# A selective-scan stage with half of its products on GpSimd and its broadcasts copied to SBUF by ACT

**Profiler page.** One profiled execution on the slowest core, in us unless ns is written; L12 is line 12 of the kernel. 1 busy time (PEld: TensorE's weight loads), 2 busy tenths in 40 slices (PEclk: granted clock), 3 DMA queues, 4 the chain that ended last, 5 costly groups with the idle time before them and its releaser, 6 DMA issues. The chain is left out here.

```text
span 2127.9 us, 33710 instructions
## 1 busy us (share of the span) xinstructions
PE 1796.1 (84%) x12659; PEld 906.2 (43%) x12659; DVE 1222.3 (57%) x2376; ACT 860.9 (40%) x1466; POOL 330.2 (16%) x770
## 2 busy tenths in 40 slices
PE   6799999966877887769998687999379999599996
PEld 3344444422333334435554433444245555255554
DVE  3433333347998995467885411112747887288883
ACT  2122222245222212336776132333127777167773
POOL 0011111110000000033222011121014223033231
PEclk8799999977998997779999689999669999799998
DMA  5250000000000000113111353000023111121111
GB/s 180 39 119 1 0 0 0 1 0 0 0 0 0 0 0 0 50 55 98 64 61 48 107 110 41 0 0 0 9 73 102 62 62 54 55 68 65 61 64 56
DMA packets 85109, 91.09 MB, mean 43 GB/s; under 512 B 10410, under 2 KB 64044, under 8 KB 84052
## 3 DMA queue, kind: packets, MB, share of 16 engines
q1 hardware_dynamic: 84948, 88.94, 14.6%
HBM read 64.61 MB, written 23.72 MB: 42 GB/s over the span
## 5 line engine op out<-in xcount | busy, mean ns | idle before, releaser
L1103 ACT ACTIVATE att_prob<-att_scoresT 128x512 f32<-128x512 f32 x864 | 474.5, 596 | 228.1 <-PE att_scoresT L1046 214.0
L1137 DVE CUSTOM_DVE_ANT_0 att_masked_row<-att_wide,mask 128x640 bf16<-128x640 f32 (+3 forms) x384 | 392.7, 1023 | 90.8 <-PE att_wide L1029 90.2
L1046 PE MATMUL att_scoresT<-a_qs,a_ks 128*128 128x128 bf16 (+3 forms) x1824 | 330.5, 270 | 19.1 <-DMA a_qs<-att_rows_m 11.8
L392 PE MATMUL moe_down<-moe_hid,m_moe_down 128*128 128x512 f32 x512 | 261.8, 598 | 0.0
L1061 PE MATMUL att_out<-att_prob,att_vh 128*9 128x128 f32 x6912 | 225.4, 274 | 2.9 <-ACT att_prob L1103 2.9
L1137 DVE CUSTOM_DVE_ANT_0 att_masked_row<-att_narrow,mask 128x128 bf16<-128x128 f32 (+3 forms) x384 | 187.2, 487 | 66.7 <-PE att_narrow L1029 66.7
L445 DVE TENSOR_TENSOR moe_hid<-moe_relu,moe_up 128x512 f32<-128x512 f32 x128 | 87.9, 687 | 224.4 <-ACT moe_relu L413 224.4
L1029 PE MATMUL att_wide<-a_ks,a_qs 125*128 125x512 bf16 (+3 forms) x768 | 208.8, 354 | 0.0
L1046 PEld LDWEIGHTS att_scoresT<-a_qs,a_ks 128*128 128x128 bf16 x1824 | 135.8, 98 | 155.1 <-ACT att_prob L1103 47.8
L1061 PEld LDWEIGHTS att_out<-att_prob,att_vh 128*9 128x9 f32 x6912 | 169.9, 90 | 33.6 <-issue 20.3
L458 POOL TENSOR_TENSOR x<-x,moe_wout 128x512 f32<-128x512 f32 x64 | 83.9, 1311 | 644.8 <-DVE moe_wout L427 373.1
(11 more groups left out here) (279 smaller groups left out, 1968.3 us busy)
## 6 DMA issues: line engine op xcount, KB each, us to landing
moe_comb<-comb SPq DMA_DIRECT2D x16, 1024.0 KB, 25.0
a_qs<-q_parts SPq DMA_DIRECT2D x96, 144.0 KB
a_ks<-k_parts SPq DMA_DIRECT2D x96, 144.0 KB
ctx<-att_ctx SPq DMA_DIRECT2D x96, 128.0 KB, 4.2
k_parts<-a_k_parts SPq DMA_DIRECT2D x20, 256.0 KB, 3.7
q_parts<-a_q_parts SPq DMA_DIRECT2D x18, 256.0 KB, 3.2
m_moe_up<-in_moe_up SPq DMA_DIRECT2D x2, 2048.0 KB, 10.0
m_moe_down<-in_moe_down SPq DMA_DIRECT2D x2, 2048.0 KB, 14.5
```

The source lines that it names most:

```text
L392: ins = nc.tensor.matmul(down[:, e % 2, :], w_down[:, k * P:(k + 1) * P], hid[:, k % (2 + LAG), :], start=c == 0, stop=c == FC - 1)
L1046: last = nc.tensor.matmul(st[:, n % 2, t * P:(t + q1 - q0) * P], ks[u % BUFS][:, kt * P:(kt + 1) * P], qs[u % BUFS][:, q0 * P:q1 * P], sta ...
L1103: nc.scalar.activation(prob[:, n % SLOTS, :], st[:, n % 2, :], ACT.Exp).then_inc(exp_done, 1)
L1137: nc.vector.tensor_tensor_reduce(masked_row[:, n % ROWS, 0:(qt + 1) * P], ps[:, 0:(qt + 1) * P], mask[:, SEQ - (qt + 1) * P:SEQ], -1.0, FL ...
```

**Timings so far.**

| what | value |
|---|---|
| time, median of 3 runs | 2124.52 us (2120.76 to 2124.75) |
| time of the profiled execution | 2129.67 us |
| its span | 2127.9 us |
| granted TensorE clock, mean | 0.909 |
| PE busy | 1796.1 us (84%) |
| DVE (VectorE) busy | 1222.3 us (57%) |
| ACT busy | 860.9 us (40%) |
| POOL (GpSimd) busy | 330.2 us (16%) |
| GpSimd `tensor_tensor`, 128x512 f32 in another stage, mean of 64 | 1311 ns |
| VectorE scans, 128x1024 f32 | 64, 146.0 us in all, 502.9 to 791.5 us of the span |

**Computes.**

```python
A = -jnp.exp(log_A)
def step(state, inp):
    u_t, d_t, B_t, C_t = inp
    dA = jnp.exp(d_t[:, :, None] * A[None])
    dB = d_t[:, :, None] * B_t[:, None, :]
    state = dA * state + dB * u_t[:, :, None]
    y_t = jnp.einsum('bn,bdn->bd', C_t, state)
    return (state, y_t)
...
y = y + u * D_param
```

**Change tried.** The input and the output product of half 1 are done by GpSimd, and those of half 0 stay on VectorE. GpSimd reads B and C from SBUF: ACT copies each broadcast there, into one buffer for B (`bs`) and one for C (`cs`), which lie in the storage of a tensor of an earlier stage. VectorE reads the broadcasts from PSUM as before, after ACT's copy. The two sequences run as one loop of 32 states (m), with no restart between them. The order in which TensorE is sent its work is new too, and the semaphores are split by the engine that signals.

```diff
 
-def mamba_scan_stage(nc, ident, bc, delta, du, a_neg, u, d_param, y):
+def mamba_scan_stage(nc, ident, bc, delta, du, a_neg, u, d_param, y, spare):
...
         pb, pc, py = s.ps("pb", [P, SEQ]), s.ps("pc", [P, SEQ]), s.ps("py", [P, DH, SEQ])
         da, dbu = s.sb("da", [P, 4, SEQ]), s.sb("dbu", [P, 2, DH, SEQ])
         h, hc = s.sb("h", [P, DH, SEQ]), s.sb("hc", [P, 4, SEQ])
+        flat = spare.rearrange("p f b t -> p (f b t)")
+        bs, cs = flat[:, 0:SEQ], flat[:, SEQ:2 * SEQ]
...
+        N = BATCH * STATE
         block = s.block()
 
...
+        def at(m):
+            b, n = divmod(m, STATE)
+            return slice(b * SEQ, (b + 1) * SEQ), n
 
         @block.tensor
         def _(pe):
...
+            def spread(ps, m, row, sem):
+                seq, n = at(m)
+                for j in range(HALVES):
+                    last = nc.tensor.matmul(ps[:, ch(j)], ident[:, row + n:row + n + 1].to_broadcast([P, P]),
+                                            bc[:, seq.start + j * CH:seq.start + (j + 1) * CH], start=True, stop=True)
+                last.then_inc(sem, 1)
+
+            def spread_b(m):
+                if m:
+                    pe.wait_ge(dbu_dve, m)
+                spread(pb, m, 0, b_ready)
+
+            def spread_c(m):
+                if m:
+                    pe.wait_ge(hc_dve, m)
+                spread(pc, m, STATE, c_ready)
+
+            def add_up(m, f):
+                _, n = at(m)
+                if f == 0:
+                    pe.wait_ge(hc_dve, m + 1)
+                else:
+                    pe.wait_ge(hc_pool, m + 1)
+                if n == 0 and m:
+                    pe.wait_ge(y_used, DH * (m // STATE - 1) + f + 1)
+                for j in range(HALVES):
+                    last = nc.tensor.matmul(py[:, f, ch(j)], ident, hc[:, (m * DH + f) % 4, ch(j)],
+                                            start=n == 0, stop=n == STATE - 1)
+                last.then_inc(y_sum, 1)
+
+            spread_b(0)
+            spread_c(0)
+            for m in range(N):
+                if m + 1 < N:
+                    spread_b(m + 1)
+                add_up(m, 0)
+                if m + 1 < N:
+                    spread_c(m + 1)
+                add_up(m, 1)
 
         @block.scalar
         def _(act):
...
+            def copy_b(m):
+                act.wait_ge(b_ready, m + 1)
+                if m:
+                    act.wait_ge(dbu_pool, m)
+                nc.scalar.activation(bs, pb[:, :], ACT.Copy).then_inc(b_copied, 1)
+
+            def copy_c(m):
+                act.wait_ge(c_ready, m + 1)
+                if m:
+                    act.wait_ge(hc_pool, m)
+                nc.scalar.activation(cs, pc[:, :], ACT.Copy).then_inc(c_copied, 1)
+
+            def decay(m, f):
+                seq, n = at(m)
+                k = m * DH + f
+                if k >= 4:
+                    act.wait_ge(scan_done, k - 3)
+                nc.scalar.activation(da[:, k % 4, :], delta[f][:, seq], ACT.Exp,
+                                     scale=a_neg[:, f, n:n + 1]).then_inc(da_done, 1)
+
+            copy_b(0)
+            for f in range(DH):
+                decay(0, f)
+            for m in range(N):
+                copy_c(m)
+                if m + 1 < N:
+                    copy_b(m + 1)
                     for f in range(DH):
...
+                        decay(m + 1, f)
 
         @block.vector
         def _(dve):
...
+            def input_term(m):
+                seq, _ = at(m)
+                dve.wait_ge(b_copied, m + 1)
+                if m >= 2:
+                    dve.wait_ge(scan_done, (m - 2) * DH + 1)
+                nc.vector.tensor_tensor(dbu[:, m % 2, 0, :], du[0][:, seq], pb[:, :], ALU.mult).then_inc(dbu_dve, 1)
+
+            def scan(m, f):
+                k = m * DH + f
+                dve.wait_ge(da_done, k + 1)
+                if f == 0:
+                    dve.wait_ge(dbu_dve, m + 1)
+                    if m:
+                        dve.wait_ge(hc_dve, m)
+                else:
+                    dve.wait_ge(dbu_pool, m + 1)
+                    if m:
+                        dve.wait_ge(hc_pool, m)
+                nc.vector.tensor_tensor_scan(h[:, f, :], da[:, k % 4, :], dbu[:, m % 2, f, :], 0.0,
+                                             ALU.mult, ALU.add).then_inc(scan_done, 1)
+
+            def output_term(m):
+                k = m * DH
+                dve.wait_ge(c_copied, m + 1)
+                dve.wait_ge(scan_done, k + 1)
+                if k >= 4:
+                    dve.wait_ge(y_sum, k - 3)
+                nc.vector.tensor_tensor(hc[:, k % 4, :], h[:, 0, :], pc[:, :], ALU.mult).then_inc(hc_dve, 1)
+
+            input_term(0)
+            for m in range(N):
+                scan(m, 0)
+                if m + 1 < N:
+                    input_term(m + 1)
+                scan(m, 1)
+                output_term(m)
+                if m % STATE == STATE - 1:
+                    b = m // STATE
+                    dve.wait_ge(y_sum, (m + 1) * DH)
+                    for f in range(DH):
+                        seq, _ = at(m)
+                        nc.vector.scalar_tensor_tensor(y[f][:, seq], u[f][:, seq], d_param[:, f:f + 1], py[:, f, :],
+                                                       ALU.mult, ALU.add).then_inc(y_used, 1)
+
+        @block.gpsimd
+        def _(pool):
+            def input_term(m):
+                seq, _ = at(m)
+                pool.wait_ge(b_copied, m + 1)
+                if m >= 2:
+                    pool.wait_ge(scan_done, (m - 2) * DH + 2)
+                nc.gpsimd.tensor_tensor(dbu[:, m % 2, 1, :], du[1][:, seq], bs, ALU.mult).then_inc(dbu_pool, 1)
+
+            def output_term(m):
+                k = m * DH + 1
+                pool.wait_ge(c_copied, m + 1)
+                pool.wait_ge(scan_done, k + 1)
+                if k >= 4:
+                    pool.wait_ge(y_sum, k - 3)
+                nc.gpsimd.tensor_tensor(hc[:, k % 4, :], h[:, 1, :], cs, ALU.mult).then_inc(hc_pool, 1)
+
+            input_term(0)
+            for m in range(N):
+                if m + 1 < N:
+                    input_term(m + 1)
+                output_term(m)
 
 
 
@@ -1502,7 +1552,7 @@
             mamba_params_stage(nc, xp, w("mam_conv_w"), w("mam_conv_b"), w("mam_x"), W["mam_dt"], w("mam_dt_b"),
                                w("mam_log_a"), u, bc, delta, du, a_neg, [A, B])
             y = [A, B]
-            mamba_scan_stage(nc, identity, bc, delta, du, a_neg, u, w("mam_d"), y)
+            mamba_scan_stage(nc, identity, bc, delta, du, a_neg, u, w("mam_d"), y, xp[:, :, :, :])
             wo = w("mam_out")
             layernorm_stage(nc, "lnm", mean256[:, :], identity, eps[:, :], y, y, u, delta,
                             [w("mam_norm_w")[:, f:f + 1] for f in range(DH)],
```

More of the change, by code:

```diff
@@ L589, in mamba_scan_stage @@
         h, hc = s.sb("h", [P, DH, SEQ]), s.sb("hc", [P, 4, SEQ])
-        b_ready, c_ready, b_used, hc_done = s.sem("b_ready"), s.sem("c_ready"), s.sem("b_used"), s.sem("hc_done")
+        flat = spare.rearrange("p f b t -> p (f b t)")
+        bs, cs = flat[:, 0:SEQ], flat[:, SEQ:2 * SEQ]
+        b_ready, c_ready, b_copied, c_copied = s.sem("b_ready"), s.sem("c_ready"), s.sem("b_copied"), s.sem("c_copied")
+        dbu_dve, dbu_pool, hc_dve, hc_pool = s.sem("dbu_dve"), s.sem("dbu_pool"), s.sem("hc_dve"), s.sem("hc_pool")
@@ L591, in mamba_scan_stage @@
         da_done, y_sum, y_used, scan_done = s.sem("da_done"), s.sem("y_sum"), s.sem("y_used"), s.sem("scan_done")
-        waited = s.sem("waited")
-        NK = STATE * DH
         HALVES = SEQ // CH
-        CREDIT = DH
+        N = BATCH * STATE
         block = s.block()
[L598 to L604, removed]
+        def at(m):
+            b, n = divmod(m, STATE)
+            return slice(b * SEQ, (b + 1) * SEQ), n
@@ L606, in _ @@
         @block.tensor
         def _(pe):
[L608 to L641, removed]
@@ L643, in _ @@
+            spread_b(0)
[7 more added lines that the diff above has]
+                add_up(m, 1)
         @block.scalar
         def _(act):
-            for b in range(BATCH):
-                for n in range(STATE):
-                    for f in range(DH):
[L648 to L652, removed]
+            def copy_b(m):
[3 more added lines that the diff above has]
+                nc.scalar.activation(bs, pb[:, :], ACT.Copy).then_inc(b_copied, 1)
```

**After the run.** New time over old: 1.1046, so slower.

The changed kernel takes 2345.52 us (2343.3 to 2348.63, four runs) against 2124.36 us (2120.76 to 2124.75, four runs) of the kernel before. The ratio is 1.1046, 95% interval 1.1027 to 1.1065: 221 us, or 10.5%, slower. That is inside the predicted range of 2260 to 2360, above its centre of 2310.

The account below looks back on a forecast made before the run. The prediction took a serial loop through TensorE, ACT and VectorE as the bound: 13.1 us plus clock loss, about 15.0 a turn against 8.89. Over 31 turns that is 189 us, less a few, about +185: 2310 us, range 2260 to 2360.

Parts of the forecast that it names:

- VectorE sets the pace before: Scan stage before the change: VectorE, never idle before scans and output products, takes 8.89 us per state.
- The new order closes a loop: Scan stage: B's broadcast for n+2 queues behind state n's sums; TensorE, ACT and VectorE run in series, 13.1 us a turn.
- The base of the turn: One loop turn: handovers 0.2, TensorE 7.14, ACT's copy 1.15, VectorE 1.21 + 2.28 + 1.21; given as 13.1 us.
- The handovers: Passing work between engines in one loop turn, put at about 0.2 us.
- The scan, priced at 2.28 us: VectorE's scan of half 1 inside the loop, taken at its length before the change, 2.28 us.
- 2.6 us a product: GpSimd's two products per state, about 2.6 us each, with room; its output product ends inside TensorE's run.
- The lower TensorE clock after each idle gap: TensorE idles some 6 us per turn, so its matmuls slow: 1.5 to 3 us more, about 15.0 us a turn.
- the two ends and the boundary between the sequences: A few us off the 189 us loss, since new code runs on at the batch boundary: about +185.
- The way to the other side: Scan stage: B's broadcasts run ahead, TensorE's 7.14 us sets the pace, 1.75 us times 32 saved: 2069 us; faster 0.03.

**Why the kernel got slower, and why the prediction came close.**

**The main cause.** The changed kernel took 2345.5 us against 2124.4, 10.5% more, because of the order in which TensorE and ACT are sent their work. The broadcast of B for the state after next stands on TensorE behind the sums of this state, and its copy on ACT stands behind the copy of C. VectorE stands still until that copy is there, and only behind it come the scan and the output product that feed the next sums. So each state runs once in series round three engines: 16.6 us in the timeline where it was 8.9. With those two orders altered and all else kept, the kernel took 2124.9 us, 0.9979 of the kernel before (0.9962 to 0.9996), so all of the 221 us came back. With TensorE's order alone altered it took 2237.95 us, about half the way, because the copy of B still stood behind the copy of C on ACT. With GpSimd's products cut to 8 columns and the order kept it still took 2302 us (one run).

**The prediction, step by step.**

- VectorE sets the pace before, at 8.89 us a state: right. Its scans had no idle time before them.
- The new order closes a loop through TensorE, ACT and VectorE: right. It could be read from the diff by asking, for each engine's queue, what stands ahead of the instruction that the next engine waits for. A forecast from busy time alone (VectorE relieved of two products, 2.2 us a state) would have said faster. The main cause is thus the one that was forecast.
- The base of the turn, 13.1 us with TensorE's 7.14, ACT's 1.15 and VectorE's 1.21 + 2.28 + 1.21: right but for the scan. The copy took 1.02. The handovers, put at 0.2, came to 0.13 us, and VectorE's instructions overlapped by 0.17. (The terms as written add up to 13.2.)
- The scan, priced at 2.28 us: this is the step that failed. It took 3.43 in the loop, because GpSimd's input product starts with VectorE's and the scan stands still until it has ended. The prediction gave GpSimd 2.6 us a product (measured: 2.36) as if it ran beside VectorE at no cost. Adding GpSimd products to the kernel before, with nothing waiting for them, took it to 2166.3 us and lengthened just the scans that they met, from 2.28 to as much as 3.55 us, and not the products that read PSUM. The missing 1.15 us is 36 us over the 31 turns of the prediction.
- The lower TensorE clock after each idle gap, estimated at 1.5 to 3 us a turn: right, with 1.9 of it used in the sum. TensorE's 16 matmuls took 9.81 us in the changed kernel (714.61 to 724.42) where they took 7.14, so 2.7 us more a turn, at a granted clock of 0.75 from 520 to 630 us against 1.00 in the same stretch of the kernel before. The clock amplified the loop: 2.7 us in each of 30 turns is some 80 of the 221 us, an estimate, since no run changes the clock alone. Once the order was altered, the granted clock there was 1.00 again.
- In sum, 16.6 us a turn where 15.0 was forecast: 1.15 from the scan and 0.8 from the clock, less 0.3 for the copy and the handovers. Over 31 turns that is 50 us, but the forecast missed by only 35.5. It had taken off some 4 us for the two ends and the boundary between the sequences, and these were worth some 18: the last turn, with no broadcast of B to wait for, took 8.95 us (1013.28 to 1022.23), and the kernel before spent 9.9 us more than 31 of its turns between its first and last output product. So it is partly luck that the total came that close.
- The way to the other side, 2069 us if the broadcasts of B ran ahead: wrong as it was priced, and for the same reason as the scan. Letting them run ahead gives 2124.9 us, since scans and GpSimd products then alternate at 8.95 us a state. Only with GpSimd's products cut to 8 columns as well, which leaves out nearly all products of half 1, did the kernel reach 2057.1 us.

**Why the offload gained nothing even in a good order.** It takes 2.2 us a state from VectorE, and in the order without the loop it gets 2.0 us of longer scans back, since a scan and a GpSimd product never run at the same time: 209.3 us for 64 scans with the products, 146.3 with those cut to 8 columns. Scans and GpSimd's products of a state, one at a time at 2.15 us each, make 8.6 us in any order, an estimate, against the 8.89 of the kernel before. The profile counts the waiting as VectorE's busy time, so VectorE looked as busy after the change (1222.0 us) as before it (1222.3) with 64 instructions fewer. That the two totals agree so closely is chance; that the scans hold waiting is seen only from the mean time of one of them, 3.34 us in place of 2.28.

The Trainium skill, in "SBUF — State Buffer", section "Who interferes with whom", says that a VectorE instruction with two SBUF inputs contends with a GpSimd instruction that reads SBUF, that one with at most one SBUF input outside the 2-port modes doesn't, and that the ports which the two engines share are an exclusive lock. That whoever issues first holds them for the whole instruction, and the other is fully blocked, it says of the 2-port modes; the traces here show the same for plain f32 scans with two SBUF inputs. Scans with both inputs in SBUF took 2.28 to 3.56 us, products with one input in PSUM 1.2 us throughout, and each of the 208 scans that started beside a running GpSimd product, in four traces, ended 2.14 to 2.16 us behind that product's end. They also show the other direction, a GpSimd product recorded with 4.36 us for 2.36 us of work.

**What stays open.** Which of GpSimd's accesses, reads or writes, a scan waits for was not tried. Nor was a version in which the input operand of the scan lies in PSUM. Nor was one in which GpSimd does a single product a state: where a GpSimd product fell wholly beside two VectorE products that read PSUM (603.40 to 605.77 us in the kernel before with GpSimd products added), no scan grew, so VectorE might be relieved of some 1.1 us a state at no cost. That is an estimate, not a result.

**What to carry to other kernels.**

When work moves to another engine, write down each engine's queue in its new order and follow one full turn, before adding up busy times: an instruction that feeds the next turn belongs ahead of those that only drain this one. Price a GpSimd instruction that reads SBUF as VectorE time wherever VectorE's own instructions there have two SBUF inputs: that is what it cost here, and beside VectorE products that read PSUM it came free. When an engine is as busy with fewer instructions, compare the mean time of one instruction before and after.

**What the runs showed of the hardware that was not expected.**

- A scan of 128x1024 f32 from SBUF doesn't slow down in proportion beside a GpSimd product but stands still until it has ended: 2.28 us alone, 2.90 where it started late into the product, and 3.27 to 3.56 us where it started early, with 2.14 to 2.16 us from the product's end to the scan's in all 208 cases of four traces.
- Neither engine's recorded duration tells work from waiting. The GpSimd input product had a mean of 4.16 us in the reordered kernel (133.1 us for 32), and 2.41 in the changed one, for the same work.
- With TensorE idle for some 6.8 us in each turn of the changed kernel its granted clock was 0.75 from 520 to 630 us, and the first four matmuls of a turn took 3.78 us where the last four took 1.88. With a gap of 1.82 us in each turn, in the kernel with both orders altered, it was 1.00 over the same stretch, and the first four took 1.98.
